# Two-block graph network: the helper steps of block 2 put on another schedule

## The diff under test

All in block 2, and in the steps of it that the end of block 1 does for the first batch:

- The table has one TensorE helper step for most units. Convolution goes by single tiles (`ag0a` to `ag0c`, `ag0`), the second MLP product by halves (`w20a`, `w20`).
- Weighted values: one key tile (an eighth) in each unit instead of a half at two units of eight.
- Everything after the second norm (`x2t0` to `ln3_apply`) is done two batches on instead of one.
- The output of attention is no longer turned to rows, divided and turned back (`or`, `ot`); the reciprocals are spread over columns on GpSimd, turned once (`rt`) and multiplied in.
- The low bank is always copied by VectorE.
- Norms are applied on GpSimd, in eight operations by tile, and the relu norm in sixteen (the first and last batch keep their old engine in part); VectorE adds epsilon.
- In each unit transposes come before scores on TensorE, and the copy of the low bank before the mask on VectorE.

```diff
-    4: ([], ["h1t0"]), 5: (["h1t1"], ["x1b"]), 6: (["g0"], ["g1", "or0", "gsplit", "or1"]), 7: ([], ["ot0"]),
-    8: (["ot1"], ["wo0", "gmid"]), 10: (["wo1"], ["ln2_stats0", "ln2_stats1"]), 11: (["ag0a"], []),
-    12: (["ag0"], ["ln2_apply0"]), 13: ([], ["ag1a", "ln2_apply1", "ag1"]), 15: (["lng_stats0"], ["x2t0"]),
...
+    0: ([], ["x2t0", "ln1_stats0"]), 1: (["x2t1"], ["w10", "ln1_stats1"]), 2: ([], ["w11", "ln1_mv", "ln1_relu"]),
+    3: ([], ["w12"]), 4: ([], ["w13"]), 5: (["h1t0"], ["gelu"]), 6: (["h1t1"], ["g0"]), 7: ([], ["g1"]),
+    8: ([], ["w20a", "gsplit"]), 9: ([], ["w20"]), 10: ([], ["w21a", "gmid", "rden"]), 11: ([], ["w21", "x1b"]),
+    12: ([], ["ag0a", "ln3_stats0"]), 13: ([], ["ag0b", "ln3_stats1"]), 14: ([], ["ag0c", "ln3_mv"]), 15: ([], ["ag0", "ln3_apply"]),
+    16: (["rt0"], ["rt1"]), 17: ([], ["ag1a", "lng_stats0"]), 18: ([], ["ag1b"]), 19: ([], ["ag1c"]), 20: ([], ["ag1"]),
+    21: ([], ["wo0", "lng_stats1"]), 22: ([], ["wo1", "lng_mv", "lng_apply"]), 23: ([], ["ln2_stats0"]), 24: ([], ["ln2_stats1"]),
+    25: ([], ["lng_relu", "keep"]), 26: (["x1t0"], ["x1t1"]), 27: ([], ["q0"]), 28: ([], ["q1", "qstack", "ln2_mv", "ln2_apply"]),
+    29: ([], ["k0"]), 30: ([], ["k1", "kstack"]), 31: (["v0"], ["v1"]),
...
-AV_AT = (10, 12)
-LO_BY_SCALAR = (1, 9, 12, 14, 23, 25, 26, 27, 28, 29, 30, 31)
-COPY_AT = 12
+AV_AT = 10
+COPY_AT = AV_AT + T
...
+        def apply_pool(c, n, k, rows_, done):
+            L = ln[c]
+            hold(L["rstd_done"], n * 2 + k + 1)
+            for t in range(T):
+                ins = nc.gpsimd.tensor_scalar(rows_[:, t, :], rows_[:, t, :], L["mv"][:, t, 0:1], L["rstd"][:, t:t + 1],
+                                              ALU.subtract, ALU.mult)
+            ins.then_inc(done, 1)
...
+                for t in range(T):
+                    ins = nc.gpsimd.tensor_scalar(h1x[:, t, :], h1x[:, t, :], L["mv"][:, t, 0:1], 0.0, ALU.subtract, ALU.max)
+                ins.then_inc(h1_sub, 1)
+                hold(h1_sub, n * 1)
+                for t in range(T):
+                    ins = nc.gpsimd.tensor_scalar(h1x[:, t, :], h1x[:, t, :], L["rstd"][:, t:t + 1], 0.0, ALU.mult, ALU.add)
+                ins.then_inc(h1_done, 2)
...
+                if s == "rden":
+                    hold(rden_done, n * 1 + 1)
+                    nc.gpsimd.tensor_copy(rdenx[:, :].rearrange("p (u d) -> p u d", d=HD), bc(rden[:, :], HD))\
+                        .then_inc(rdenx_done, 1)
...
+                if s in ("rt0", "rt1"):
+                    nc.vector.tensor_tensor(fT[:, cols], bank, oT[:, cols], ALU.mult).then_inc(aux_free, 1)
...
-            def values_half(bt, q, par, half):
+            def values_step(bt, q, par, j, start):
...
-                for j in range(HT * half, HT * (half + 1)):
-                    for h in range(H):
...
+                for h in range(H):
+                    ins = nc.tensor.matmul(banks[HD * h:HD * (h + 1), BANK_O, 0:QN], vrow[:, par, j, HD * h:HD * (h + 1)],
+                                           pt[:, q % 2, j, h, :], start=(j == 0), stop=(j == T - 1),
+                                           tile_position=(0, HD * h))
...
                 for u in range(UNITS):
+                    if bk != 0 or u >= 2:
+                        transpose_unit(*late(bt, u, 2))
+                    aside(0, u)
...
                     if u % 2 == 0:
                         scores_pair(bt, u, par)
-                    aside(0, u)
-                    if bk != 0 or u >= 2:
-                        transpose_unit(*late(bt, u, 2))
...
+                    ago, q, j = quarter_at(u, AV_AT)
+                    if not (ago and bk == 0):
+                        values_step(bt - ago, q, (par + ago) % 2, j, None if bk == 0 else start)
                     aside(1, u)
```

More of the change, by code:

```diff
@@ L297, in statistics, with moments @@
             L = ln[c]
-            i = n * 2 + k
             for t in range(HT * half, HT * (half + 1)):
                 ins = nc.vector.bn_stats(L["stats"][:, t, :], src[:, t, :])
[L301 to L306, removed]
+            if half == 1:
+                ins.then_inc(L["stats_done"], 1)
+        def moments(c, n, k):
+            L = ln[c]
+            i = n * 2 + k
             hold_dve(L["stats_done"], i + 1)
@@ L310, in statistics, with apply @@
             ins.then_inc(L["mv_done"], 1)
-        def apply(c, n, k, rows_, half, done):
+            hold_dve(L["mv_done"], i + 1)
+            nc.vector.tensor_scalar(L["ve"][:, :], L["mv"][:, :, 1], EPS, None, ALU.add).then_inc(L["ve_done"], 1)
+        def apply(c, n, k, rows_, done):
             L = ln[c]
[L314 to L319, removed]
+            hold_dve(L["rstd_done"], n * 2 + k + 1)
+            for t in range(T):
+                ins = nc.vector.tensor_scalar(rows_[:, t, :], rows_[:, t, :], L["mv"][:, t, 0:1], L["rstd"][:, t:t + 1],
+                                              ALU.subtract, ALU.mult)
+            ins.then_inc(done, 1)
         def dve_step(s, n, value):
@@ L328, in dve_step @@
                 statistics("next", n, 0, h1x, k)
+            if s == "ln1_mv":
+                if not isinstance(n, int) or n > 0:
+                    hold_dve(lng_applied, n * 1)
+                moments("next", n, 0)
+                if isinstance(n, int) and n == 0:
+                    L = ln["next"]
+                    hold_dve(L["rstd_done"], 1)
+                    nc.vector.scalar_tensor_tensor(out=L["nmr"][:, :], in0=L["mv"][:, :, 0], scalar=-1.0, in1=L["rstd"][:, :],
+                                                   op0=ALU.mult, op1=ALU.mult).then_inc(nmr_done, 1)
             if s == "gsplit":
@@ L345, in dve_step @@
                 statistics("next", n, 1, gf, k)
-            if s in ("lng_apply0", "lng_apply1"):
-                apply("next", n, 1, gf, k, lng_applied)
-                if isinstance(n, int) and n == 0 and k == 1:
+            if s == "lng_mv":
+                hold_dve(h1_done, n * 2 + 2)
+                moments("next", n, 1)
+            if s == "lng_apply" and isinstance(n, int) and n == 0:
+                    apply("next", n, 1, gf, lng_applied)
                     nc.vector.wait_ge(lng_applied, 1)
@@ L397, in pe_step @@
                 nc.tensor.sem_inc(held_pe, 1)
[L398 to L403, removed]
+            if s[:2] == "ag":
+                ins = convolve(HT * int(s[2]) + "abcd".index(s[3:] or "d"))
             if s in ("h1t0", "h1t1"):
@@ L532, in lists @@
                 steps = [s for u in range(T) for half in AUX1_LAST[u] for s in half] + TAIL1
-                banked = [s for s in steps if (s in BANKED and s not in POST2)
+                banked = [s for s in steps if (s in BANKED and lag_of(s) < 0)
                           or s in ("pw0", "pw1", "norm", "last", "nd", "ot0", "ot1", "fo0", "fo1")]
@@ L1230, in block2 @@
         PER = len(BANKED)
[L1231 to L1242, removed]
+        PREPS = len([s for s in BANKED if lag_of(s) < 0])
@@ new lines, in block2, with beside, value @@
+        LATE = len([s for s in BANKED if lag_of(s) == 2])
+        def beside(bt, bk):
+            if bk == B - 1:
+                table = {u: BESIDE_LAST.get(u, ([], [])) for u in range(UNITS)}
+            else:
+                keep = lambda s: bk is None or bk >= lag_of(s)
+                table = {u: [[s for s in half if keep(s)] for half in BESIDE[u]] for u in range(UNITS)}
+            order = [s for u in range(UNITS) for half in table[u] for s in half if s.rstrip("'") in BANKED]
+            start = (0, PREPS)[bk] if bk in (0, 1) else bt * PER - (PER - PREPS) - LATE
+            def value(s):
+                name = s.rstrip("'")
+                name = PART_OF.get(name, AFTER.get(name, name))
+                return start + order.index(name + s[len(s.rstrip("'")):]) + 1 if name in BANKED else None
+            return table, order, start, value
@@ L1244, in block2 @@
         P2 = Preparation(nc, banks, shared, prep, aux_ready, aux_free, held_pool, held_dve, held_pe)
         def batches(eng, body):
-            body(0, 0, 0)
-            with eng.Fori(0, (B - 2) // 2) as i:
-                for k in (1, 2):
+            for bt in (0, 1):
+                body(bt, bt % 2, bt)
+            with eng.Fori(0, (B - 4) // 2) as i:
+                for k in (2, 3):
                     body(i * 2 + k, k % 2, None)
-            body(B - 1, (B - 1) % 2, B - 1)
+            for bt in (B - 2, B - 1):
+                body(bt, bt % 2, bt)
@@ L1303, in swap_halves, with post_step @@
                     sp.dma_start(dst[a:a + 2 * HD, :], src[b:b + 2 * HD, :]).then_inc(swap_in, 16)
-            def post_step(s, n, value):
+            def post_step(s, n, value, par):
+                if s == "x1b":
+                    if value is not None:
+                        hold(aux_free, value)
+                    sp.dma_start(x1b, rows(kept_dram[par])).then_inc(x1_back, 16)
                 if s == "ln3_stats0":
@@ L1309, in post_step @@
```

(110 more changed lines are left out.)

219 lines of the change are left out of this document (102 added, 117 removed), and 12 rows, old and new, of tables (BESIDE, BESIDE_LAST).

## The computation

```python
xp = einsum('mn,bnf->bmf', L_norm, x)        # L_norm = 2 adj / lam_max - I
h  = relu(layernorm(xp @ Wc + bc, g1, be1))
x1 = h + x
q, k, v = x1 @ Wq, x1 @ Wk, x1 @ Wv          # 4 heads of 32
scores = q k^T / sqrt(32), masked by adj
o  = softmax(scores) v
x2 = layernorm(x1 + o @ Wo + bo, g2, be2)
m  = gelu(x2 @ W1 + b1) @ W2 + b2
out = x + layernorm(x2 + m, g3, be3)
```

## Where the time went without the edit

| | before |
|---|---|
| time, median of 3 runs | 1381.7 us (1380.61 to 1384.31) |
| the profiled execution's own time | 1381.81 us |
| its span | 1380.0 us |
| TensorE busy | 1173.2 us (85%) |
| VectorE busy | 885.4 us (64%) |
| ScalarE busy | 826.5 us (60%) |
| GpSimd busy | 406.7 us (29%) |
| granted TensorE clock, mean | 0.961 |
| chain that ended last | PE 40%, ACT 12%, DVE 8%, issue 6%, POOL 2% |

### Its profile

One profiled execution on the slowest core, in us unless ns is written; L12 is line 12 of the kernel. 1 busy time (PEld: TensorE's weight loads), 2 busy tenths in 40 slices (PEclk: granted clock), 3 DMA queues, 4 the chain that ended last, 5 costly groups with the idle time before them and its releaser, 6 DMA issues.

```text
span 1380.0 us, 28320 instructions
## 1 busy us (share of the span) xinstructions
PE 1173.2 (85%) x10162; PEld 763.8 (55%) x10162; DVE 885.4 (64%) x2074; ACT 826.5 (60%) x1468; POOL 406.7 (29%) x404
## 2 busy tenths in 40 slices
PE   4699999999984888899899798888889889988853
PEld 2455555555662555665566475565566557554532
DVE  5776767767743575676776567667666667666632
ACT  3444554445412658668758757957766885785731
POOL 3333333333320210342332232323234223222121
PEclk9899999999996999999999999999999999999976
DMA  6001101110002002002002101200200210210011
GB/s 191 16 1 32 31 0 30 30 30 18 14 16 69 2 16 54 2 16 67 19 2 70 34 1 47 55 2 28 75 2 1 70 32 2 54 32 1 17 31 31
DMA packets 65231, 42.84 MB, mean 31 GB/s; under 512 B 2256, under 2 KB 62032, under 8 KB 65104
## 3 DMA queue, kind: packets, MB, share of 16 engines
q1 hardware_dynamic: 65104, 41.17, 10.8%
HBM read 22.28 MB, written 12.58 MB: 25 GB/s over the span
## 4 chain that ended last, share of the span: by engine, by line
PE 40%; ACT 12%; DVE 8%; issue 6%; POOL 2%; DMA 0%; DVEq 0%; ACTq 0%; SPq 0%; POOLq 0%
PE banks L1661 10%; PE banks L1650 7%; PE banks L383 6%; PE banks L1676 5%; ACT prob L1431 4%; PE banks L371 3%; DVE prob L1563 3%; PE banks L1634 3%; PE banks L1626 2%; PE banks L415 2%; PE banks L364 2%; ACT h1x L268 1%; ACT pt L1452 1%; ACT pt L1441 1%; ACT hid L1426 1%
## 5 line engine op out<-in xcount | busy, mean ns | idle before, releaser
L1563 DVE CUSTOM_DVE_ANT_0 prob<-banks,off 128x1024 f32<-128x1024 f32 x256 | 310.3, 1218 | 191.8 <-PE banks L1650 188.9
L1431 ACT ACTIVATE prob<-prob,ntop 128x1024 f32<-128x1024 f32 x256 | 294.4, 1150 | 27.9 <-DVE ntop L1563 20.7
L1661 PE MATMUL banks<-ident,prob 128*128 128x128 f32 x2048 | 278.7, 280 | 30.1 <-ACT pt L1441 22.8
L1661 PEld LDWEIGHTS banks<-ident,prob 128*128 128x128 f32 x2048 | 230.0, 143 | 129.2 <-issue 93.9
L1452 ACT ACTIVATE pt<-banks 128x512 f32<-128x512 f32 x256 | 153.2, 598 | 83.9 <-PE banks L1661 82.1
L1650 PE MATMUL banks<-qk 32*128 32x512 f32 x512 | 148.8, 658 | 42.1 <-DVE ntop L1563 28.1
L1650 PE MATMUL banks<-kswap,qswap 32*128 32x512 f32 x512 | 148.8, 658 | 0.0
L760 ACT ACTIVATE prob<-banks,nmax 128x1024 f32<-128x1024 f32 x64 | 71.3, 1113 | 122.9 <-DVE nmax L882 122.8
L1068 PE MATMUL banks<-hT 128*128 128x512 f32 x256 | 127.1, 620 | 6.3 <-ACT prob L760 4.8
L1572 DVE COPY pt<-banks 128x512 f32<-128x512 f32 x160 | 109.7, 686 | 30.7 <-PE banks L1661 30.6
L1676 PE MATMUL banks<-pt,vrow 128*32 128x256 f32 x2048 | 125.9, 387 | 0.7 <-issue 0.7
(11 more groups left out here) (152 smaller groups left out, 1716.2 us busy)
## 6 DMA issues: line engine op xcount, KB each, us to landing
xin<-in_x SPq DMA_DIRECT2D x8, 512.0 KB, 4.5
pt<-in_adj SPq DMA_DIRECT2D x8, 512.0 KB, 10.5
after_block<-xn SPq DMA_DIRECT2D x8, 512.0 KB, 3.5
h1x<-after_block SPq DMA_DIRECT2D x8, 512.0 KB, 4.1
x_of_two_batches<-h1x SPq DMA_DIRECT2D x8, 512.0 KB, 3.2
qswap<-qk SPq DMA_DIRECT2D x16, 256.0 KB, 3.4
hid<-x_of_two_batches SPq DMA_DIRECT2D x8, 512.0 KB, 5.5
hid<-after_block SPq DMA_DIRECT2D x8, 512.0 KB, 4.0
```

The costliest lines, as they stand in the source:

```text
L1431: nc.scalar.activation(prob[:, u % SLOTS, :], prob[:, u % SLOTS, :], ACT.Exp, bias=ntop[:, u:u + 1], scale=-1.0, accum_out=den[:, par, u:u ...
L1563: nc.vector.tensor_tensor_reduce(prob[:, u % SLOTS, :], scores[u % 2], off[:, u // H, :], 1.0, 3.0e38, ALU.add, ALU.min, ntop[:, u:u + 1]) ...
L1661: ins = nc.tensor.transpose(banks[:, BANK_T + half, P * q:P * (q + 1)], prob[:, u % SLOTS, P * t:P * (t + 1)], ident[:, :])
```

## Measured

Run time went up by 8.1%.

With the change the kernel takes 1495.04 us (1493.67 to 1495.98) beside 1383.01 us for the kernel before, measured with it: a ratio of 1.0809, 95% interval 1.0785 to 1.0833, some 112 us slower.

What follows compares the result with a forecast made beforehand. Block 2 was taken as bound by TensorE, but not tightly. From 1381.7 us, less 42 for idle time, less 10 for transposes, plus 8 for added changes, it predicted about 1337 us, range 1305 to 1378.

Steps and rivals of the forecast that it cites:

- GpSimd gains 32 to 40 small operations, about 0.3 us each, on an engine with much room: Norms in block 2: small GpSimd operations at an eighth of 2.36 us each, some 12 us a batch.
- the way to slower: GpSimd's norm chain stops VectorE and TensorE four times a batch, 4 us each, near 1400 us; slower given 0.17.
- half of the smoothing: Half the gain from cutting lumps into one conv tile, one eighth and one helper step; whole gain put at 42 us.
- 24 more changes between transposes and weighted values, 0.04 us each, 8 us: TensorE in block 2: 24 more such changes per batch cost 1 us a batch, 8 us in all.
- Two fifths of the idle time go, 42 us: TensorE idles about 100 us over eight batches because of lumps; cutting them saves 42 us.
- Eight transposes a batch fewer, 10 us: Turns of attention output on TensorE: eight transposes at 0.163 us fall away, 1.3 us a batch, 10 us in all.
- The moved work comes out even on VectorE: VectorE takes 12 copies of 0.69 us a batch and gives up normalisations, 19.5 and 16.7 us in four batches.

## Afterwards

### Why the prediction was wrong

The forecast was 1337 us, faster. The kernel took 1495 us. **The main cause is the norms on GpSimd, at the places that the new table gives them**: with seven of their eight operations left out at each place the changed kernel took 1395.1 us, 100 us less. Moved alone into the kernel before, at their old places, they cost 42 us (1422.3 against 1380.2 us).

**The step that failed: "GpSimd gains 32 to 40 small operations, about 0.3 us each, on an engine with much room."** Two things in it were wrong.

- The size. I took an eighth of an operation on 1024 elements (2.36 us). The operations on 128 elements took 0.79 us (subtract and multiply), so eight took 6.2 us, not 2.4. With multiply and add at the same place they took 0.45 us, and the kernel fell from 1495.0 to 1478.3 us. The Trainium skill ("GPSIMD Engine Reference", section 4.1, Engine selection) names VectorE for elementwise work on a tile and calls GpSimd roughly line-rate where there is one input. The traces agree with that only for the shortest form, multiply with one column and add zero (0.37 us, where VectorE took 0.34 us for this shape), and not for subtract and multiply with two columns (0.79 us).
- The room. That an engine is busy 31% of the time says nothing about a chain that passes through it. I wrote of this chain as the way to slower, with some 9 us from the moments to the last affine step against "three or four units (10 to 13 us)". That stretch took 13.3 us, and 14.7 us with the addition and up to the turn that TensorE waits for. The units ahead of it were not average ones: 23 to 25 have no helper step on TensorE. TensorE's work was used up 7.1 us after the moments, and it stood for 7.60 us in each middle batch and for 4.6 us at another place.

The sum of that way to slower was wrong as well. Four stops a batch of 4 us each are 16 us a batch, some 110 to 130 us in all. With them and half of the smoothing lost, the forecast's own terms come to about 1470 to 1490 us and not to 1400. The rival that I gave too little weight thus named most of the measured loss, with waits of other lengths and at fewer places.

**What a wait costs beyond its length.** I counted only the wait. After 7.6 us of idleness TensorE worked at a granted clock of 0.50, and a pair of score matmuls took 1.23 us instead of 0.70. The Trainium skill ("TensorE: Matmul & The Clock Gate", What's actually happening) says that recent activity sets the gate; the trace agrees, with 0.50 after the wait and 0.98 in the 12 us from 901 us on. These waits are not all of it: from 700 to 1160 us the clock was 0.99 before and 0.93 after the change, but still 0.95 with GpSimd's norm work left out, and 0.98 with the weighted values in halves as well.

**"24 more changes between transposes and weighted values, 0.04 us each, 8 us": mis-sized.** Eight such matmuls alone take 0.64 us, thirty-two together 1.93 us. From these two I estimate 0.21 us for each block of its own; 24 more make 5.1 us a batch, 41 us in all. The group went from 15.5 to 21.3 us a batch. Put back to halves, with GpSimd's norm work out, the kernel fell from 1395.1 to 1370.4 us.

**"Two fifths of the idle time go, 42 us": too much.** With GpSimd's norm work left out and the weighted values in halves the kernel took 1370.4 us beside 1382.7 us, so all gains together are 12 us, and that in a kernel in which nobody does most of the norms. TensorE was then busy 110.8 us of 120, where it was 106.3, and a middle batch took 108.8 us instead of 112.5 (from first mask to first mask, in the traces). From the last batch's first mask to the end, though, it took 181 us instead of 163. Post-processing done one batch later piles up there, which I had not counted; it leaves the second batch lighter in return (100 us instead of 111). The gelu, now between two copies that TensorE waits for, stops it for up to 2.7 us a batch in the changed kernel, and for 3.52 us with only GpSimd's norm work left out.

**"Eight transposes a batch fewer, 10 us": the matmuls went; what they gave was not measured alone.** TensorE has 64 fewer and, with the other changes, 52 us more busy time.

**"The moved work comes out even on VectorE": nearly right.** Its busy time went from 885.4 to 901.3 us.

**The cause is not that GpSimd is the wrong place for the norms in this table and VectorE the right one.** With all norms on their old engines, one unit behind their moments, the kernel still took 1474.2 us, 79 us more than with GpSimd's norm work left out: the waits became four of 2.6 to 3.5 us, three of them behind VectorE and ScalarE working a norm in one piece in front of a mask or a copy, one behind the gelu. Turning the order inside a unit back gave 23 us; turning eighths and copies back as well left 1454.1 us. What these runs point to is that the new table leaves too little room behind each norm, whoever works it; no run gave the norms more room in it, so this is argued and not shown. Which of the table, the later post-processing, the single convolution tiles and the reciprocals in columns makes up those last 5% stays open, and so does why the granted clock is 0.92 there.

### What to carry to other kernels

Before a step moves to an idle engine, follow its chain to the instruction that waits for it, and hold that against the work that the bounding engine has queued ahead at that very place, not against an average unit. Take the time of a small operation from one of the same size, operation and engine, and not as a fraction of a large one. Smoothing by finer pieces pays a price for each piece (here some 0.2 us). And a step that is moved a batch later is still owed at the end.

### What the runs showed of the hardware

- The time of GpSimd's tensor_scalar on 128x128 elements in f32 depends on the operation: 793 ns for subtract and multiply, 711 for subtract and maximum, 719 for add and maximum, 638 for maximum and multiply with constants, 461 for add and multiply, 449 for multiply and add with two columns, 372 with one. On 128x8 elements it is 198 ns.
- Weighted values in blocks of 8 matmuls took 0.67 us a block, in blocks of 32 it was 1.93 us: 38% more per matmul.
- Each of the seven waits of 7.6 to 7.8 us on TensorE was followed by a granted clock of 0.50 in the next 3 us.
- Before the gelu and after it ScalarE loaded a table, 1.28 us each time.
